# Projection front: tiles written out, tile numbers of seven chunks found in one batch, two chunks' sines in one activation, one root for both norms, the last chunk pipelined

### Which function is being tuned?

```python
h = (x - mean(x)) / sqrt(var(x) + eps)              # outer norm; the residual uses h
x_norm = (h - mean(h)) / sqrt(var(h) + eps) * g + b # inner norm
q, k, v = x_norm @ Wq.T + bq, x_norm @ Wk.T + bk, x_norm @ Wv.T + bv
# per edge (100000, sorted by dst), used later:
attn = silu(sum(q[dst] * k[src] * dk)) * cutoff(edge_weight)
cutoff(r) = 0.5 * (cos(r * pi / 5) + 1) * (r < 5)
msg = v[src] * dv * attn;   agg = segment_sum(msg, dst)
```

### What does the change do?

- All 49 tiles are written out, without a hardware loop.
- The tile numbers of the seven chunks are computed in one batch at the first tile, and their table (2 x 840 numbers) is stored at once; the gathers read their row from it.
- Chunks 0 to 5 are taken up in pairs every twelve tiles: one sine of two chunks, and the records of the two stored at neighbouring tiles. Buffers for them are doubled.
- The eighth chunk's search, gather and preparation lie within the last seven tiles; its row of the table is turned by TensorE and stored as two runs of 120 numbers. The loop after the tiles prepares one chunk ahead, so a ninth, empty one is gathered and prepared too, and not stored.
- The two norms take one square root, over both rows.

```diff
 
-    for u in range(STEP):
-        body(u, u % 2, u // 2, False)
-        between(0, u)
-    with eng.Fori(1, CH_IN) as c:
-        for u in range(STEP):
-            body(STEP * c + u, u % 2, STEP // 2 * c + u // 2, False)
-            between(c, u)
-    for u in range(STEP + 1):
-        t = STEP * CH_IN + u
+    for t in range(NT):
         body(t, t % 2, t // 2, t == NT - 1)
...
         def norm_scales(dve, act_sem, chain, sqrt_sem, step):
 
-            def refine(dst, v):
-
-                chain(dve.reciprocal(dst, tmp_b))
-                chain(dve.tensor_tensor(tmp_b, dst, dst, ALU.mult))
-                chain(dve.tensor_tensor(tmp_b, tmp_b, tmp_a, ALU.mult))
-                chain(dve.tensor_scalar(tmp_b, tmp_b, -0.5, 1.5, ALU.mult, ALU.add))
-                chain(dve.tensor_tensor(dst, dst, tmp_b, ALU.mult))
-
+            both, est, root = ln_s[:, 6:8, :], ln_s[:, 2:4, :], ln_s[:, 4:6, :]
             ev, od = stats[:, :, 1], stats[:, :, 4]
             chain(dve.tensor_tensor(mean, ev, od, ALU.add))
             chain(dve.tensor_scalar(mean, mean, 0.5, None, ALU.mult))
             chain(dve.tensor_tensor(tmp_a, ev, od, ALU.subtract))
-            chain(dve.tensor_scalar(tmp_a, tmp_a, 0.5, None, ALU.mult))
-            chain(dve.tensor_tensor(tmp_a, tmp_a, tmp_a, ALU.mult))
+            chain(dve.scalar_tensor_tensor(out=tmp_a, in0=tmp_a, scalar=0.25, in1=tmp_a, op0=ALU.mult, op1=ALU.mult))
             chain(dve.tensor_tensor(var, stats[:, :, 2], stats[:, :, 5], ALU.add))
             chain(dve.scalar_tensor_tensor(out=var, in0=var, scalar=1.0 / D, in1=tmp_a, op0=ALU.mult, op1=ALU.add))
-            dve.tensor_scalar(tmp_a, var, EPS, None, ALU.add).then_inc(sqrt_sem, 1)
+            chain(dve.tensor_scalar(tmp_a, var, EPS, None, ALU.add))
+
+            chain(dve.reciprocal(tmp_b, tmp_a))
+            chain(dve.tensor_tensor(tmp_b, tmp_b, var, ALU.mult))
+            dve.tensor_scalar(tmp_b, tmp_b, EPS, None, ALU.add).then_inc(sqrt_sem, 1)
             dve.wait_ge(act_sem, step + 1)
-            refine(rstd, tmp_a)
-
-            chain(dve.tensor_tensor(tmp_a, rstd, rstd, ALU.mult))
-            chain(dve.tensor_tensor(tmp_a, tmp_a, var, ALU.mult))
-            dve.tensor_scalar(tmp_a, tmp_a, EPS, None, ALU.add).then_inc(sqrt_sem, 1)
-            dve.wait_ge(act_sem, step + 2)
-            refine(rstd2, tmp_a)
+
+            chain(dve.reciprocal(est, root))
+            chain(dve.tensor_tensor(root, est, est, ALU.mult))
+            chain(dve.tensor_tensor(root, root, both, ALU.mult))
+            chain(dve.tensor_scalar(root, root, -0.5, 1.5, ALU.mult, ALU.add))
+            chain(dve.tensor_tensor(est, est, root, ALU.mult))
             chain(dve.tensor_tensor(rstd2, rstd2, rstd, ALU.mult))
             chain(dve.scalar_tensor_tensor(out=bias_r, in0=mean, scalar=-1.0, in1=rstd, op0=ALU.mult, op1=ALU.mult))
             chain(dve.scalar_tensor_tensor(out=bias_s, in0=mean, scalar=-1.0, in1=rstd2, op0=ALU.mult, op1=ALU.mult))
 
...
         def norm_roots(act, act_sem, sqrt_sem):
 
-            for k in range(2):
-                act.wait_ge(sqrt_sem, k + 1)
-                act.activation(tmp_b, tmp_a, ACT.Sqrt).then_inc(act_sem, 1)
+            act.wait_ge(sqrt_sem, 1)
+            act.activation(ln_s[:, 4:6, :], ln_s[:, 6:8, :], ACT.Sqrt).then_inc(act_sem, 1)
...
+            LATE = 1
+
+            def pair_at(c):
+
+                if c < 2 or c % 2 and c != CH_IN:
+                    return ()
+                if c == CH_IN:
+                    return ((c - 1, (c - 1) % 2, 3),)
+                return ((c - 2, 0, 3), (c - 1, 1, 4))
...
-                sp.sem_inc(chunk_stored, 64)
+                sp.sem_inc(chunk_stored, 32)
+                sp.sem_inc(tabs_stored, 16 * (CH_IN - 2))
...
-                def store_tiles(k):
-                    sp.wait_ge(tiles_given, k + 1)
-                    sp.dma_start(rel_rows[ds(k * CH, CH), :], rel_b[0:CH, :]).then_inc(chunk_stored, 16)
-                    with nc.allow_non_contiguous_dma(reason="one number a partition"):
-                        for m in range(2):
-                            sp.dma_start(item_tab[m, ds(k * CH, CH)].unsqueeze(1), tab_out[0:CH, m:m + 1]) \
-                                .then_inc(chunk_stored, 16)
-
-                def store_metas(k):
+                def store_rels(k, s):
+                    sp.wait_ge(rels_given, k + 1)
+                    sp.dma_start(rel_rows[ds(k * CH, CH), :], rel_b[0:CH, s, :]).then_inc(chunk_stored, 16)
+
+                def store_metas(k, s):
                     sp.wait_ge(meta_copied, k + 1)
                     sp.dma_start(meta_cols[ds(k * HALVES_CH, HALVES_CH)].rearrange("h p m -> p h m"),
-                                 meta_out[:, :, :, :].rearrange("p h k u -> p h (k u)")).then_inc(chunk_stored, 16)
+                                 meta_out[:, s, :, :, :].rearrange("p h k u -> p h (k u)")).then_inc(chunk_stored, 16)
 
                 def between(c, u):
-                    if not (isinstance(c, int) and c == 0):
-                        if u == 3:
-                            store_tiles(c - 1)
-                        elif u == 4:
-                            store_metas(c - 1)
+                    if c == 0 and u == 1:
+                        sp.wait_ge(tabs_known, 1)
+                        with nc.allow_non_contiguous_dma(reason="one number a partition and chunk"):
+                            for m in range(2):
+                                sp.dma_start(item_tab[m, 0:CH_IN * CH].rearrange("(c p) -> p c", p=CH),
+                                             tab_all[0:CH, :, m]).then_inc(tabs_stored, 16)
+                    for k, s, at in pair_at(c):
+                        if u == at:
+                            store_rels(k, s)
+                            store_metas(k, s)
 
                 over_tiles_and_chunks(sp, store, between)
                 sp.wait_ge(s_count, 1)
                 chunks = more_chunks(sp)
                 with sp.Fori(CH_IN, chunks) as k:
-                    store_tiles(k)
-                    store_metas(k)
+                    store_rels(k, LATE)
+                    sp.wait_ge(rows_copied, k + 1)
+                    sp.sem_inc(gate_sp1, 1)
+                    sp.dma_start(item_tab[:, ds(k * CH, CH)], tab_row[:, 0:CH]).then_inc(tabs_stored, 16)
+                    store_metas(k, LATE)
...
-                def gather_chunk(k):
-                    pool.wait_ge(tiles_known, k + 1)
-                    pool.sem_inc(gate_p, 1)
+                def gather_chunk(tile):
                     for row, name in ((src_g, "src"), (dst_g, "dst"), (ew_g, "edge_weight")):
                         pool.indirect_dma_start(row[0:CH, :], None, a[name],
-                                                bass.IndirectOffsetOnAxis(ap=tab_i[0:CH, 0:1], axis=0)) \
-                            .then_inc(gathered, 16)
+                                                bass.IndirectOffsetOnAxis(ap=tile, axis=0)).then_inc(gathered, 16)
 
                 def between(k, u):
-                    if u == 0 and not (isinstance(k, int) and k == CH_IN):
-                        gather_chunk(k)
+                    if k < CH_IN and u == 0:
+                        pool.wait_ge(tabs_known, 1)
+                        pool.sem_inc(gate_p, 1)
+                        slot_free(pool, prepared, k)
+                        pool.sem_inc(gate_p, 1)
+                        gather_chunk(tab_all[0:CH, k, 0:1])
+                    elif k == CH_IN and u == 1:
+                        pool.wait_ge(tiles_known, CH_IN + 1)
+                        pool.sem_inc(gate_p, 1)
+                        pool.wait_ge(prepared, k)
+                        pool.sem_inc(gate_p, 1)
+                        gather_chunk(tab_i[0:CH, :])
 
                 over_tiles_and_chunks(pool, split_q, between)
                 pool.wait_ge(s_count, 1)
                 with pool.Fori(CH_IN, more_chunks(pool)) as k:
-                    gather_chunk(k)
+                    pool.wait_ge(tiles_known, k + 2)
+                    pool.sem_inc(gate_p, 1)
+                    gather_chunk(tab_i[0:CH, :])
 
...
                 def between(c, u):
-                    if u == 2 and not (isinstance(c, int) and c == 0):
-                        turn_weights(c - 1)
+                    if u == 1 and pair_at(c):
+                        turn_weights(c - 1, slice(0, len(pair_at(c))))
...
                 with act.Fori(CH_IN, more_chunks(act)) as k:
-                    turn_weights(k)
+                    turn_weights(k, slice(LATE, LATE + 1))
...
+                def all_tiles():
+                    shape = [P, CH_IN, NT]
+                    less = [P, CH_IN, NT - 1]
+                    c(dve.tensor_tensor(big[:, :, 0:NT - 1], upto[:, 0:NT - 1].unsqueeze(1).to_broadcast(less),
+                                        jj[:, :].unsqueeze(2).to_broadcast(less), ALU.is_le))
```

(238 more changed lines are left out.)

10 lines of the change are left out of this document (2 added, 8 removed).

### What did one profiled run look like?

The page is one execution under the profiler, slowest core; times in us unless marked ns, Lnnn a source line. Parts: engine busy times, 40 slices in busy tenths (PEclk is TensorE's granted clock), DMA queues, the critical chain, the costliest instruction groups (busy, mean ns, idle before and its releaser), DMA issues. The chain is left out here.

```text
span 2441.5 us, 61719 instructions
## 1 busy us (share of the span) xinstructions
PE 2147.9 (88%) x13633; PEld 1685.2 (69%) x13634; DVE 1902.4 (78%) x5685; ACT 1400.6 (57%) x2608; POOL 1442.6 (59%) x1484
## 2 busy tenths in 40 slices
PE   2876399999999999999999999687199999999998
PEld 1765266666666666666666666576199999999998
DVE  7665399999999999999999999666256566656654
ACT  0543467677766667767776777366144444544453
POOL 0443377777777777777777877436634344434422
PEclk6988599999999999999999999887599999999999
DMA  3679377787777778788777877554332333232222
GB/s 128 126 116 113 105 220 227 224 230 224 232 226 224 223 225 230 231 224 232 224 231 223 232 228 227 158 178 155 128 75 56 62 77 74 43 77 64 48 45 43
DMA packets 283113, 391.04 MB, mean 160 GB/s; under 512 B 74881, under 2 KB 212625, under 8 KB 282942
## 3 DMA queue, kind: packets, MB, share of 16 engines
q0 software_dynamic: 93120, 267.12, 39.2%
q1 hardware_dynamic: 182894, 117.02, 20.1%
q10 hardware_dynamic: 7056, 6.43, 0.9%
HBM read 333.70 MB, written 57.74 MB: 160 GB/s over the span
## 5 line engine op out<-in xcount | busy, mean ns | idle before, releaser
L967 POOL DMA_INDIRECT kv_in<-kv_table,src_i x864 | 821.7, 951 | 292.6 <-issue 245.5
L1108 DVE TENSOR_TENSOR kv_in<-kv_in,dkv 128x1024 f32<-128x1024 f32 x432 | 525.4, 1216 | 11.8 <-ACT dkv L1008 11.2
L1072 PE MATMUL agg_ps<-kv_in,onehot 128*128 128x256 f32 x1728 | 475.4, 398 | 18.2 <-DVE agg L1149 9.0
L1008 ACT ACTIVATE dkv<-dkv 128x1024 f32<-128x1024 f32 x432 | 435.1, 1007 | 80.7 <-PE dkv L1046 74.3
L1769 POOL DMA_INDIRECT out_x<-weighed,row_i x106 | 164.6, 1553 | 405.7 <-DVEq L1951 375.5
L1072 PEld LDWEIGHTS agg_ps<-kv_in,onehot 128*128 128x128 f32 x1728 | 292.9, 189 | 92.8 <-issue 51.1
L1877 ACT ACTIVATE h_ps<-h_ps,b_cols 128x256 f32<-128x256 f32 x424 | 171.4, 446 | 301.5 <-PE h_ps L1829 301.4
L1136 DVE CUSTOM_DVE_ANT_0 kv_in<-kv_in,q_ps 128x256 f32<-128x256 f32 x864 | 324.8, 412 | 7.8 <-PE q_ps L1062 7.6
L1061 PEld LDWEIGHTS q_ps<-q_hi,onehot_t 128*128 128x128 f32 x864 | 162.4, 188 | 176.4 <-issue 176.4
L1061 PE MATMUL q_ps<-q_hi,onehot_t 128*128 x864 | 268.8, 333 | 16.1 <-issue 11.8
L1126 DVE TENSOR_SCALAR onehot<-iota_free,meta_in,factor 128x128 f32<-128x128 f32 x864 | 264.9, 375 | 0.2
(11 more groups left out here) (292 smaller groups left out, 4672.5 us busy)
## 6 DMA issues: line engine op xcount, KB each, us to landing
rel_in<-rel_rows SPq DMA_DIRECT2D x216, 128.0 KB
ea_in<-in_edge_attr_t SPq DMA_DIRECT2D x864, 32.0 KB
xs<-slot_x SPq DMA_DIRECT2D x55, 272.0 KB
kv_in<-kv_table,src_i POOLq DMA_INDIRECT x864, 3.8
kv_table<-kv_out SPq DMA_DIRECT2D x49, 256.0 KB
w_raw<-in_w POOLq DMA_DIRECT2D x12, 1024.0 KB
agg<-in_x SPq DMA_DIRECT2D x7, 896.0 KB, 10.4
res_table<-agg ACTq DMA_DIRECT2D x49, 128.0 KB, 2.5
```

The source lines that it names most:

```text
L967: pool.indirect_dma_start(kv_in[:, u, :], None, kv_table, bass.IndirectOffsetOnAxis(ap=src_i[:, h, u:u + 1], axis=0)) \
L1008: act.activation(dkv[:, p % 3, :, :], dkv[:, p % 3, :, :], ACT.Silu).then_inc(dkv_silu[p % 3], 1)
L1072: mm = pe.matmul(agg_ps[:, 0:D], onehot[:, p % 3, k, :], kv_in[:, 2 * p + k, D:2 * D], start=(k == 0), stop=(k == 1))
L1108: dve.tensor_tensor(kv, kv, dkv[:, p % 3, :, :], ALU.mult).then_inc(kv_made[p % 3], 1)
```

### What were the times without the change?

| | |
|---|---|
| time, median of 3 runs | 2439.48 us (2437.11 to 2441.32) |
| profiled execution | 2443.43 us, span 2441.5 us |
| PE / DVE / ACT / POOL busy | 2147.9 / 1902.4 / 1400.6 / 1442.6 us |
| 58.50 to 242.90 us (the tiles) | PE 138.45, DVE 110.96, ACT 84.52, POOL 75.88 us busy; granted clock 0.87, DMA share 0.77 |
| 236.00 to 258.70 us (the eighth chunk) | PE 2.24, DVE 7.42, ACT 11.61, POOL 5.19 us busy |
| 258.70 to 269.80 us (before the next stage) | all four 0.00 us busy; DMA share 0.10 |

### What did the forecast say?

The prediction took the steady front to be bound by hand-offs, not one busy engine. Its terms, -24 + 12 + 4 + 2 - 1 - 3 = -10 us, gave about 2429 us, stated as 2428 us, range 2405 to 2442 us.

### Did it help?

New time over old: 0.9834, so faster.

The kernel after takes 2398.4 us (median of 4 runs, 2397.41 to 2400.86) against 2439.16 us before, a ratio of 0.9834 with a 95% interval of 0.9817 to 0.9851: about 40.5 us faster, where 11 had been forecast; the time lies below the forecast range (2405 to 2442 us).

A forecast was written before the change was run, and what follows sets the result against it.

The forecast's parts named there:

- The step that failed: Chunk records: they drained in 9.4 us with VectorE idle, and the change was said not to shrink the transfers.
- a term of +12 us: Steady front: two chunks' records stored one tile apart queue before two k/v slots, 4 us a pair, 12 us for three.
- -24 us for TensorE's stalls and the slower clock behind them: Turns of the tile loop: of 39.6 us of TensorE waits for turned_lo, 24 us gone, half clock after stalls included.
- +4 for the burst: Front: the table of all chunks, 1,680 single numbers, goes out in one burst and costs 4 us of stall.
- +2 for the batch: Front: the batch that finds the tiles costs 2 us more than one search, estimated from counting operations.
- The end was sized at 3 us: After the tiles: late chunk prepared earlier, its sine still behind 11.21 us of blanking; shorter record path saves 3 us.
- Writing out (part of the term of 24 us): Tile loop: the change removes the turns themselves; counted within the 24 us, with no size of its own.
- the halved sines: ScalarE in the front: the change halves the sines and their table loads; no size of its own.
- The search: Seven turns of the front: the per-chunk search for tiles leaves VectorE; no size of its own.
- The single root: Norms: one square root saves 1 us, estimated from counting operations.

### Why was the prediction wrong?

**The direction was right and the size was not: 11 us were forecast (2428 us, in a range of 2405 to 2442) and 40.5 measured (2398.4 us). The main cause of the gain, the largest part that the runs single out, is that stores of single numbers held back all other stores of the front, and the change takes them out of the tiles.** Done alone in the kernel before, storing the seven chunks' table at once instead of 240 numbers a chunk made it 14.6 us faster (ratio 0.9940), although this adds some 4 us of VectorE's work and a wait of 8.7 us near the start. Undone alone in the kernel after, it cost 9 to 12 us (2407.2 against 2398.4 us; ratio 0.9883 instead of 0.9834). The waits of VectorE for a free k/v buffer show it: 23.0 us in eight waits before, one of 8.7 us with the table stored at once, and 32.6 us in eleven waits with the single numbers put back. So does the mean busy share of the DMA engines during the tiles: 0.76 to 0.79 in the three profiles with 240 numbers a chunk and the old search, 0.47 with the table at once. The rows of rel_rows, which go out just ahead of the numbers, are not the cause: with the table at once they still went out with every chunk, and no chunk made VectorE wait for a buffer. The rest of the 40.5 us is shared by the search, the writing out and the end, told below, and by a later stage whose code is unchanged.

**The step that failed: the 9.4 us of the last wait were read as the time that one chunk's records need.** From it came a term of +12 us, for records that are now stored in pairs. In the trace of the kernel before, the 1,296 packets of the records had moved by about 260.9 us, after some 1.4 us of traffic, and the wait ended at 268.3 us. It was named after the records because they were last in the queue; what it waited for were 240 numbers of four bytes, issued 1.5 us ahead of them. When the same numbers were sent 9.5 us ahead of the records, the wait was 2.7 us. The kernel after stores its records in pairs, and at the pairs a k/v buffer was waited for once, 1.1 us. So a cost was booked for what stays that belonged to what goes.

**In the tiles this one term is nearly the whole miss, partly by luck.** The forecast for them was -24 us for TensorE's stalls and the slower clock behind them, +12 for the pairs, +4 for the burst and +2 for the batch, together -6; the two profiles show -20.6 (180.0 to 159.4). Of the 39.6 us in which TensorE waited for turned_lo, about 31 went, and its products took 6.8 us less (133.9 to 127.1 us) at a granted clock of 0.91 instead of 0.88: some -38 where -24 had been forecast. Against this stand two new stalls at the batch and the burst, 14.1 us where 6 had been booked, and 7.0 us more of waits for normed (0.3 to 7.3 us), for which nothing had been: some +21. The errors cancel: -38 and +21 make -17, where -24 and +6 make -18. The 3.6 us that are left lie in TensorE's other idle time, which was not followed up.

The delay crosses queues. ScalarE's last wait for its own res_table stores, of 128 KB each, was 8.8 us before (8.8 again in a second profile), 9.3 with only the tiles written out and 9.5 with the single numbers put back, against 1.6 in the two kernels of the old form with the table stored at once, and 3.3 after. In all of these the seventh chunk's records were stored within 2 us of that store, so they are not the cause. The Trainium skill says in "DMA: Bandwidth & Descriptors", under "Queues, rings and completion order", that a DMA's semaphore increment lands only after every earlier write from the same DMA engine, across its queues; this trace agrees: ScalarE's last store was issued at 233.34 us, 1 us behind the 240 numbers that SyncE's queue had sent (232.29), and its wait of 8.8 us ended at 242.44.

**The end was sized at 3 us and gave 10.1 (26.3 to 16.2 us).** The prediction saw that the eighth chunk's sine stands behind 11.21 us of blanking, and stopped there. The sine then starts directly after the blanking instead of 1.1 us later, as forecast. The larger part is again the table: it is sent off some 8 us ahead of the records and has time to complete while ScalarE still blanks, so the last wait is 3.0 us instead of 9.4. Of the 10.1 us, 6.3 lie between the issue of the records and the next stage (11.4 us before, 5.1 after), 1.9 come from the blanking, which ends sooner after the last tile, since ScalarE's wait ahead of it is shorter, and 2.0 from the sine and the steps behind it. With single numbers sent equally early that wait was 2.7 us; with the late chunk in its old order it was 8.3 to 9.0 us in three kernels. Against this, the last seven tiles now carry the eighth chunk's search and preparation: from the seventh-last tile to the last they took 19.8 us, and 14.3 us in the kernel that has the tiles written out and the table at once but not this.

**Writing out (part of the term of 24 us) was sized too high, and for the wrong reason.** Alone it was worth 6.6 us (0.9973). The stalls at the turns of the loop stayed, 3.3 and 4.7 us in two neighbouring turns, since VectorE was waiting for the k/v buffer (1.5 and 2.9 us) and then searching (some 3 us) there. With the table stored at once as well, the mean turn fell from 20.3 to 18.7 us. What left with the loop were table loads on ScalarE, which the prediction put down to the halved sines: in the loop each turn had two, one at the first copy and one at the sine, as this part of the timeline of the kernel before shows.

```profile
138.39 1.28 ACT L469 ACT_TABLE_LOAD   x1 [1.55 <-PE tp L759]
...
145.52 1.28 ACT L486 ACT_TABLE_LOAD   x1 [0.59 <-DVE ew_turn L664]
```

Written out, with as many sines as before, there was one load in all. The Trainium skill gives both halves of this: "ScalarE: Activation LUTs", under "Table sets: the hidden batching unit", says that cheap functions such as copy are in every set, and "ScalarE activation tables: per-element evaluation and per-set limits", under "Table sets in the compiler and the runtime", that the loads are placed per block. The traces agree: twelve loads with the loop and one without it.

**The search was on the path.** Put back in six chunks of the kernel after, it cost 9 to 15 us (2407.73 against 2398.4 us; ratio 0.9894 instead of 0.9834) for 15.2 us of VectorE's work; by the profiles the tiles grew by 8.8 us. The prediction had counted it as gain, inside its 24 us, without a size of its own. With the tiles written out and the table at once, but the search per chunk kept, 21.0 of the 40.5 us were there (0.9914).

**The smaller terms.** The burst of 1,680 numbers was sized at 4 us of stall; VectorE waited 11.5 us behind it and TensorE 9.6 (VectorE 8.7 to 10.2 us in the three other kernels with the burst). The batch took 6.0 us against 2.9 for one old search: 3 us more where 2 were forecast. The single root saved 1.2 us where 1 was forecast.

**What stays open.** In the first two profiles 11.5 of 44.7 us came from the edge stage, whose code the diff does not change. A second profile of the unchanged kernel before gave 1254.2 us for it, and the six kernels with an edited front 1245.3 to 1250.4. It is thinly spread: the loads of src_i, one in each of 72 steps, lie 17.42 us apart on average before (17.37 in the second profile) and 17.26 after. TensorE's idle time ahead of its agg_ps products was 18.2 and 19.4 us in the two profiles of the kernel before and 10.8 to 13.6 in the other six, so not all of it is the execution's own spread. The edit with the least in it shows the same: with the tiles only written out, the edge stage was 8.9 us shorter than in the second profile of the kernel before, and all that lies ahead of it 2.3 us. Why a changed front shortens a later stage was not found; where the code lies is a possible cause that no run tried. How the rest of the gain is shared between the search and the pairs was not measured either: the pairs were never run alone. The kernel after with the search put back and the kernel before with the tiles written out and the table at once both search in every turn; the first, which has the pairs and the single root, took 19.6 us a turn and the second 18.7, so there is no sign that the pairs saved time in the tiles.

### What carries over to other kernels?

A wait is named after the transfer that was last in the queue; before its length is taken as that transfer's price, look at when its packets moved. Here 1.4 us of packets wore a label of 9.4 us. Stores of single numbers are best few and early, and with little behind them: here 240 of them with every chunk kept k/v buffers busy, for waits of up to 7.0 us at a time and 23.0 us in all, and 1,680 at once cost a single wait of 8.7 to 11.5 us. When a loop holds a function with a table of its own, count the table loads per turn: writing the loop out can remove them although the work stays.

### What did the runs show of the hardware that was not expected?

- Stores of four-byte numbers do not cost in proportion to their count. 240 of them, issued at 256.96 us, delayed completion to 268.3 us, 11.3 us later; 1,680, issued at 70.96 us, kept the k/v buffer until 88.89 us, at most 17.9 us. In the first case each of two stores writes 120 neighbouring numbers, in the second each partition writes seven numbers 480 bytes apart; whether that sets the difference was not tried.
- During such a delay the view of the DMA engines may show no traffic at all: none between 260.9 and 268.3 us. Where other stores stand behind the numbers it shows the engines busy instead: the mean busy share over the tiles was 0.76 to 0.79 in the kernels of the old form with 240 numbers a chunk, and 0.47 to 0.54 in the four kernels with the one burst.
- Small stores on one engine's queue delay the completion of another's: ScalarE's last wait was 8.8 to 9.5 us in the kernels with single numbers in the tiles and 1.6 to 3.8 us in those without.
